# Edge stage in flush units of 256 edges with weight products made two tiles at a time, and graph convolutions normalised by a diagonal product

## What was changed

- The groups are padded to whole flush units of 256 edges: 72 flush units, 144 tiles. The accumulation on TensorE starts and stops every 2 tiles, and VectorE flushes every 2 tiles. Two main banks alternate; the fifth block has one bank (bank 2) for all units, handed over by a semaphore of its own.
- TensorE makes the weights of two tiles in a row, two tiles ahead, into four banks (3 to 6); the messages have four buffers and are made two tiles ahead. The edge network has one bank (7) in place of two, and its third step moves from the fourth turn to the third.
- The first layer of the edge network uses two products (high and low matrix) on half the rows, in place of one product on doubled rows; the doubled rows are no longer loaded.
- The six vector message blocks of a tile are one VectorE instruction of 768 elements in place of two of 384.
- In the convolutions VectorE makes a diagonal matrix of the inverse sums, and the transposition becomes a product with that diagonal; the GpSimd instruction is gone.

```diff
@@ -29,9 +29,11 @@
...
 NG = N // GW
-NU = E // UNIT + NG
+FUNIT = 2 * P
+NF = E // FUNIT + NG
+NU = NF * FUNIT // UNIT
 PAIRS = NU // 2
-assert NU == 2 * PAIRS
+assert NU == 2 * PAIRS and NF * FUNIT == NU * UNIT
 ACC_W = 640
...
@@ -502,12 +504,12 @@
...
-                    s.link(dve.tensor_scalar(sc_i[:, 0, :], ps[2][:, NG:2 * NG], float(UNIT - 1), None, ALU.add))
-                    s.link(dve.tensor_scalar(sc_i[:, 1, :], sc_i[:, 0, :], 9, None, ALU.logical_shift_right))
+                    s.link(dve.tensor_scalar(sc_i[:, 0, :], ps[2][:, NG:2 * NG], float(FUNIT - 1), None, ALU.add))
+                    s.link(dve.tensor_scalar(sc_i[:, 1, :], sc_i[:, 0, :], 8, None, ALU.logical_shift_right))
                     s.link(dve.tensor_copy(sc[:, 0, :], sc_i[:, 1, :]))
...
                     s.link(dve.tensor_tensor(sc[:, 2, :], sc[:, 1, :], sc[:, 0, :], ALU.subtract))
-                    s.link(dve.tensor_scalar(sc[:, 3, :], sc[:, 2, :], float(UNIT), -1.0, ALU.mult, ALU.add))
+                    s.link(dve.tensor_scalar(sc[:, 3, :], sc[:, 2, :], float(FUNIT), -1.0, ALU.mult, ALU.add))
                     s.link(dve.tensor_tensor(sc[:, 4, :], ps[2][:, 0:NG], sc[:, 3, :], ALU.add))
...
@@ -983,29 +985,31 @@
...
                 sem(n) for n in ("s_ln1a", "s_ln1ar", "s_ln1b", "s_ln1br", "s_ln2", "s_ln2r"))
-            s_w4, s_gate_pe, s_o2c = (sem(n) for n in ("s_w4", "s_gate_pe", "s_o2c"))
+            s_w4, s_gate_pe, s_o2c, s_flx = (sem(n) for n in ("s_w4", "s_gate_pe", "s_o2c", "s_flx"))
             STEPS, COPIES = 5, 7
-            STEP_AT = {0: 0, 1: 1, 3: 2, 4: 3, 6: 4}
+            STEP_AT = {0: 0, 1: 1, 2: 2, 4: 3, 6: 4}
...
                     def edges(u):
-                        return records.ap()[bass.ds(u * UNIT, UNIT), :].rearrange("(p t) k -> p t k", p=P)
+                        return records.ap()[bass.ds(u * UNIT, UNIT), :].rearrange("(h p t) k -> p h t k", h=UNIT // FUNIT, p=P)
...
                         for u in range(2):
-                            for copy in range(2):
-                                sp.dma_start(ra[:, b, :, copy, u, :], edges(p * 2 + u)[:, :, R_EF:R_Y]).then_inc(s_ra[b], 16)
+                            for h in range(UNIT // FUNIT):
+                                sp.dma_start(ra[:, b, h * FT:(h + 1) * FT, u, :], edges(p * 2 + u)[:, h, :, R_EF:R_Y])\
+                                    .then_inc(s_ra[b], 16)
...
                         for u in range(2):
-                            sp.dma_start(rb[:, b, u, :, :], edges(p * 2 + u)).then_inc(s_rl[b], 16)
+                            sp.dma_start(rb[:, b, u, :, :].rearrange("p (h t) k -> p h t k", h=UNIT // FUNIT), edges(p * 2 + u))\
+                                .then_inc(s_rl[b], 16)
...
                     sp.wait_ge(s_lows, 3)
-                    for group in range(8):
-                        u = group // 2 % 2
+                    for group in range(4):
+                        u = group // 2
                         sp.dma_start(wmA[group * 8:(group + 1) * 8, u * HID:(u + 1) * HID], wm1).then_inc(s_wm, 16)
...
@@ -1140,13 +1140,15 @@
...
                             for k in range(UT):
-                                mm = pe.transpose(ps[6][0:EFP, k * P:(k + 1) * P],
-                                                  ra[:, b, k, :, :, :].rearrange("p a u k -> p (a u k)"), ident[:, :])
+                                mm = pe.transpose(ps[MLP_BANK][0:EFR, k * P:(k + 1) * P],
+                                                  ra[:, b, k, :, :].rearrange("p u k -> p (u k)"), ident[:, :])
                         else:
-                            pe.wait_ge(s_mc, p * COPIES + min(step, 3))
+                            pe.wait_ge(s_mc, p * COPIES + step)
                             pe.sem_inc(s_gate_pe, 1)
-                            w, t = ((wmA_s[:, :], efT), (wmB[:, :], hA), (wmC[:, 0, :], hB), (wmC[:, 1, :], hB))[step - 1]
-                            mm = pe.matmul(ps[6 + step % 2][:, :], w, t[:, :], start=True, stop=True)
+                            ws, t = (((wmA_s[0][:, :], wmA_s[1][:, :]), efT), ((wmB[:, :],), hA),
+                                     ((wmC[:, 0, :],), hB), ((wmC[:, 1, :],), hB))[step - 1]
+                            for n, w in enumerate(ws):
+                                mm = pe.matmul(ps[MLP_BANK][:, :], w, t[:, :], start=(n == 0), stop=(n == len(ws) - 1))
                         mm.then_inc(s_m, 1)
...
@@ -1154,46 +1156,51 @@
...
                             pe.wait_ge(s_h3, p * 2 + u + 1)
-                        if not isinstance(p, int) or p * PT + i >= 2:
-                            pe.wait_ge(s_msg, p * PT + i - 1)
+                        if not isinstance(p, int) or p * PT + i >= 4:
+                            pe.wait_ge(s_msg, p * PT + i - 3)
                         for part in range(2):
-                            mm = pe.matmul(ps[4 + i % 2][:, :], h3[:, b, u, k * P:(k + 1) * P], wm4_s[part][:, :],
+                            mm = pe.matmul(ps[W_BANK + i % 4][:, :], h3[:, b, u, k * P:(k + 1) * P], wm4_s[part][:, :],
                                            start=(part == 0), stop=(part == 1))
...
-                        u, k = divmod(i, UT)
+                        unit, k = p * (PT // FT) + i // FT, i % FT
                         if k == 0:
-                            pe.wait_ge(s_fl, p * 2 + u + 1)
+                            pe.wait_ge(s_fl, unit + 1)
                         pe.wait_ge(s_msg, p * PT + i + 1)
...
                         pe.sem_inc(s_gate_pe, 1)
-                        rows, m = ohy[:, i % OHB, :, :], msg[:, i % 2, :, :]
-                        main, extra = ps[u], ps[2 + u]
+                        rows, m = ohy[:, i % OHB, :, :], msg[:, i % MSGB, :, :]
+                        main, extra = ps[i // FT % 2], ps[EXTRA_BANK]
                         lower = ((main, 0, 0, 0), (main, 1, 0, 2), (main, 2, 0, 3), (main, 3, 0, 4), (extra, 0, 1, 5))
...
                         for n in range(5):
+                            if n == 4 and k == 0:
+                                pe.wait_ge(s_flx, unit + 1)
+                                pe.sem_inc(s_gate_pe, 1)
                             bank, col, y, blk = lower[n]
                             pe.matmul(bank[0:GW, col * MUL:(col + 1) * MUL], rows[:, y, :], m[:, blk, :],
-                                      start=(k == 0 and n in (0, 4)), stop=(k == UT - 1 and n >= 3), skip_group_check=True)
+                                      start=(k == 0 and n in (0, 4)), stop=(k == FT - 1 and n >= 3), skip_group_check=True)
                             bank, col, y, blk = upper_[n]
                             mm = pe.matmul(bank[GW:P, col * MUL:(col + 1) * MUL], rows[:, y, :], m[:, blk, :],
-                                           start=(k == 0 and n == 0), stop=(k == UT - 1 and n == 4), skip_group_check=True)
+                                           start=(k == 0 and n == 0), stop=(k == FT - 1 and n == 4), skip_group_check=True)
                         mm.then_inc(s_sc, 1)
...
-                        for i in range(PT):
-                            if i < PT - 1:
-                                weights(p, b, i + 1)
-                            elif more:
-                                weights(p + 1, 1 - b, 0)
-                            if more and i in STEP_AT:
-                                edge_mlp(p + 1, turn, 1 - b, STEP_AT[i])
-                            scatter(p, i)
-
-                    pe.wait_ge(s_wm, 16 * 14)
+                        for i in range(0, PT, 2):
+                            for ahead in (i + 2, i + 3):
+                                if ahead < PT:
+                                    weights(p, b, ahead)
+                                elif more:
+                                    weights(p + 1, 1 - b, ahead - PT)
+                            for j in (i, i + 1):
+                                if more and j in STEP_AT:
+                                    edge_mlp(p + 1, turn, 1 - b, STEP_AT[j])
+                                scatter(p, j)
+
+                    pe.wait_ge(s_wm, 16 * 10)
                     pe.wait_ge(s_lows, 5)
...
@@ -1366,48 +1373,52 @@
...
-                        feat, w, out_ = sg[:, i, :], ps[4 + i % 2], msg[:, i % 2, :, :]
-                        dve.wait_ge(s_sc, p * PT + i + 1)
+                        feat, w, out_ = sg[:, i, :], ps[W_BANK + i % 4], msg[:, i % MSGB, :, :]
+                        if not isinstance(p, int) or p * PT + i >= MSGB:
+                            dve.wait_ge(s_sc, p * PT + i - MSGB + 1 + 2)
                         dve.wait_ge(s_sg[i], turn * 16 + 16)
...
                                           feat[:, None, 0:MUL].to_broadcast([P, 2, MUL]), ALU.mult)
-                        for part in range(2):
-                            ins = dve.tensor_tensor(out_[:, 2 + part * 3:5 + part * 3, :],
```

(127 more changed lines are left out.)

## The program it belongs to

```python
# layer 3, MUL = 128, HIDDEN = 64
h = edge_feats                                   # [E, 8]
for W in (W_mlp1, W_mlp2, W_mlp3):
    h = 1.679177 * silu(h @ W / sqrt(W.shape[0]))
w1, w2, w3, w4 = split(h @ W_mlp4 / sqrt(64), 4) # [E, 128] each
s0, s1 = x0[sender], x1[sender]                  # [E, 128], [E, 128, 3]
y0, y1 = edge_attrs[:, 0:1], edge_attrs[:, 1:4]
p1 = w1 * s0 * y0
p2 = (w2 * s0)[:, :, None] * y1[:, None, :]
p3 = w3[:, :, None] * s1 * y0[:, None, :]
p4 = w4 * einsum('eum,em->eu', s1, y1) / sqrt(3)
msg0 = segment_sum(concat([p1, p4]), receiver)
msg1 = segment_sum(concat([p2, p3]), receiver)
...
# layer 4, twice, 4 heads of 256
h = (x @ W).reshape(N, 4, 256)
e = leaky_relu(a_src[src] + a_dst[dst], 0.2)
e = exp(e - segment_max(e, dst)[dst])
alpha = e / (segment_sum(e, dst)[dst] + 1e-16)
out = segment_sum(alpha[:, :, None] * h[src], dst) + bias
```

## The kernel as it stood

| | before |
|---|---|
| median of 3 runs | 1224.33 us (1222.17 to 1224.92) |
| profiled execution: its own time, its span | 1222.91 us, 1221.2 us |
| busy over the span: PE, DVE, ACT, POOL | 1122.3, 699.0, 501.0, 507.4 us |
| 700 to 760 us (edge stage): PE, DVE, ACT, POOL busy | 60.00, 41.28, 39.22, 32.79 us |
| 1150 to 1221 us (second convolution, output): PE, DVE, ACT, POOL busy | 59.13, 34.96, 26.87, 12.30 us |
| granted clock of TensorE, 640 to 960 us | 1.00 |

### One profiled run, no edit

The page is one execution under the profiler, slowest core; times in us unless marked ns, Lnnn a source line. Parts: engine busy times, 40 slices in busy tenths (PEclk is TensorE's granted clock), DMA queues, the critical chain, the costliest instruction groups (busy, mean ns, idle before and its releaser), DMA issues. The chain is left out here.

```text
span 1221.2 us, 23337 instructions
## 1 busy us (share of the span) xinstructions
PE 1122.3 (92%) x7269; PEld 783.2 (64%) x7301; DVE 699.0 (57%) x1843; ACT 501.0 (41%) x1253; POOL 507.4 (42%) x417
## 2 busy tenths in 40 slices
PE   4999978899999999995699999999999978899888
PEld 2444467687878878874566666666666654764573
DVE  8759889643151241424467666766666657723653
ACT  3000079522130231321466666666666424721560
POOL 5777774050722804501455555555645201300220
PEclk9999989899999999997799999999999989999999
DMA  7100000210210211101556566565565320000000
GB/s 269 43 10 9 9 10 4 104 70 1 103 69 10 94 69 40 63 0 19 150 145 171 157 157 170 141 150 142 141 156 107 68 70 1 1 1 0 1 1 35
DMA packets 86267, 90.34 MB, mean 74 GB/s; under 512 B 56465, under 2 KB 59601, under 8 KB 85970
## 3 DMA queue, kind: packets, MB, share of 16 engines
q0 software_dynamic: 16896, 43.53, 13.6%
q1 hardware_dynamic: 69330, 46.30, 13.1%
HBM read 84.17 MB, written 5.64 MB: 74 GB/s over the span
## 5 line engine op out<-in xcount | busy, mean ns | idle before, releaser
L1178 PEld LDWEIGHTS bank<-msg,ohy 128*64 128x64 f32 x1600 | 172.4, 138 | 82.7 <-issue 82.7
L1071 POOL DMA_INDIRECT shared<-xup_dram,rb x160 | 152.2, 952 | 161.3 <-DVE msg L1377 83.7
L1178 PE MATMUL bank<-msg,ohy 128*64 128x128 f32 x1600 | 211.2, 280 | 6.8 <-DVE msg L1377 6.8
L1181 PE MATMUL bank<-msg,ohy 128*64 128x128 f32 x1600 | 211.3, 280 | 0.0
L1181 PEld LDWEIGHTS bank<-msg,ohy 128*64 128x64 f32 x1600 | 172.4, 138 | 0.0
L1272 ACT ACTIVATE ohy<-oh,rb 128x64 f32<-128x64 f32 x640 | 162.7, 334 | 4.2 <-PE bank L1181 2.5
L1377 DVE TENSOR_TENSOR msg<-bank,shared 128x384 f32<-128x384 f32 x320 | 161.5, 545 | 0.0
L292 POOL DMA_INDIRECT records<-rec,pos_i x128 | 137.0, 1070 | 41.1 <-issue 40.1
L1374 DVE TENSOR_TENSOR msg<-bank,shared 128x256 f32<-128x256 f32 x160 | 67.2, 420 | 111.5 <-PE bank L1160 101.3
L334 PE MATMUL bank<-ohs,ohd 128*128 128x512 bf16 x480 | 110.7, 382 | 4.5 <-DVE ohs L527 2.8
L1570 POOL TENSOR_SCALAR pn<-pc,ri 128x512 f32<-128x512 f32 x32 | 34.4, 1076 | 187.5 <-DVE ri L1627 182.3
(11 more groups left out here) (277 smaller groups left out, 2283.2 us busy)
## 6 DMA issues: line engine op xcount, KB each, us to landing
w_sb<-in_L_gnn_W_dram SPq DMA_DIRECT2D x12, 512.0 KB
stage<-in_L_gnn_Wq_dram SPq DMA_DIRECT2D x4, 1024.0 KB, 5.2
stage<-in_L_gnn_Wk_dram SPq DMA_DIRECT2D x4, 1024.0 KB, 7.2
stage<-in_L_gnn_Wv_dram SPq DMA_DIRECT2D x4, 1024.0 KB, 5.1
stage<-in_L_gnn_Wskip_dram SPq DMA_DIRECT2D x4, 1024.0 KB, 5.0
stage<-in_L_gnn_Wlin_dram SPq DMA_DIRECT2D x4, 1024.0 KB, 5.2
ra<-records SPq DMA_DIRECT2D x80, 32.0 KB
shared<-xup_dram,rb POOLq DMA_INDIRECT x160, 3.5
```

The lines of the kernel that those rows point to most:

```text
L1071: pool.indirect_dma_start(sg[:, i, :], None, xup_dram.ap()[:, :], bass.IndirectOffsetOnAxis(ap=rb[:, b, u, k, R_SRC:R_SRC + 1].bitcast(I32 ...
L1178: pe.matmul(bank[0:GW, col * MUL:(col + 1) * MUL], rows[:, y, :], m[:, blk, :], start=(k == 0 and n in (0, 4)), stop=(k == UT - 1 and n >= ...
L1181: mm = pe.matmul(bank[GW:P, col * MUL:(col + 1) * MUL], rows[:, y, :], m[:, blk, :], start=(k == 0 and n == 0), stop=(k == UT - 1 and n == ...
```

## A guess before measuring

The prediction took TensorE to bound the edge stage. Gains of 37 (tile count), 17 (inside a tile) and 11 us (convolutions) sum to 65 us, so 1224 - 65 = 1159 us, range 1136 to 1183 us.

## On the chip

Change in run time: -4.3%.

The changed kernel takes 1170.69 us (median of 4 runs, 1169.46 to 1173.63), the kernel before 1223.98 us beside it; the ratio is 0.957 (95% interval 0.9549 to 0.9591). It is 53 us faster; 65 us had been forecast, with a range of 1136 to 1183 us.

The account below looks back on a forecast made before the run.

Parts of the forecast that it names:

- 37 from the tile count: Edge stage: padding groups to 256 edges instead of 512 leaves 144 tiles for 160; 16 tiles at 2.33 us save 37 us.
- 17 from the order of the products: Inside an edge-stage tile: fewer changes between scatter and weight products take 0.12 us off each of 144 tiles, 17 us.
- 11 from the convolutions: Convolutions: a VectorE diagonal replaces GpSimd's normalising; half of TensorE's 21.6 us of waits counted as gain, 11 us.
- TensorE being busy without a gap at 2.33 us a tile: Edge stage: TensorE bounds it, 2.33 us a tile, about 373 us for 160 tiles, with no gap for another engine.
- a short wait for the next activations: Edge-stage tile: a short wait for the next edge weights, not sized separately, already netted into the 0.12 us a tile.
- VectorE would not take over: Edge stage: despite flushes every second tile, +0.17 us, VectorE stays near 1.9 us a tile against 2.2.
- the strongest case on the other side: Edge stage: doubled flushes and single extra bank chain TensorE to VectorE, 2.65 us a tile, about 1233 us; slower given 0.03.
- VectorE would be near its limit: Convolutions: with the diagonal, perhaps 0.2 us, VectorE is close to the limit, so only half of 21.6 us counts.

## Afterwards

### Why the prediction was nearly right

The forecast was a gain of 65 us: 37 from the tile count, 17 from the order of the products, 11 from the convolutions. Measured were 53. All three terms were too high, the first by only 1 us, and the last rested on a wrong ground.

The main cause of the gain is the tile count. Padding the eight groups to 256 edges instead of 512 leaves 144 tiles for 160, and a tile costs TensorE the same either way: with the 512-edge units alone put back, the edge stage was 36.0 us longer (362.57 against 326.54 us), the profiled execution too, and the kernel about 30 us slower by the timed ratios, in executions with a higher mean granted clock. The forecast had 37 us for it, from TensorE being busy without a gap at 2.33 us a tile. This step stands.

The order of the products inside a tile had been priced at 17 us, 0.12 us off each of 144 tiles, a short wait for the next activations included. Apart from that wait the size was right: the row of four weight products took 1.04 us for two tiles (the forecast said about 1.1), which saves 0.78 us in a pair of units (8 tiles), two scatters in a row save 0.42 us, and the second first-layer product costs 0.23 us. That is 0.97 us a pair, just 0.12 us a tile, before the wait. The mis-sized term is the wait. The row brings TensorE to the next pair's first weight products only two scatters after the network step that feeds them, and ScalarE's two passes and GpSimd's 1.27 us instruction take longer: the scatters end, and TensorE stands 0.68 us more (0.62 us as the trace's own wait). This happens in 17 of the 18 pairs, since the last has no next one, and costs 12 us in all. What is left is 0.31 us a pair, 6 us. The stage without the count shrank by 9.9 us (372.45 to 362.57 us with 512-edge units). The 4 us beyond the steady pairs lie in the first pair (22.34 to 21.42 us, partly at the lower granted clock, 0.5 of full) and the last (14.44 to 11.25 us). The last pair has fewer weight products to make, since they run two tiles ahead, so a part of this is work moved in front of the stage; no run took these 4 us apart.

Two runs carry this. With that network step moved one turn earlier the wait fell from 8.1 to 0.3 us in 13 pairs and the stage was 6.0 us shorter, half of what the wait had cost. The other half went because the moved step cuts a row of two scatters: by the starts the scatters, the weight products and the network of a pair take 0.34 us more together. With the weight products made one tile at a time the wait was gone too, but a pair took 18.90 us for 18.36 and the stage was 8.6 us longer. The two-tile row is a gain with a wait attached.

That VectorE would not take over, although it flushes twice as often, was right. It was busy 45.9 of 60 us, and in 240 us it waited 49.4 us for TensorE before its flushes. The wide message instruction, 948 ns in place of two of 545, brought nothing by itself: with it split in two again the kernel took 1170.47 us, against 1170.69. So the strongest case on the other side, a chain from TensorE to VectorE at every second tile at 2.65 us a tile, did not arise; a tile took 2.30 us, and with flushes every fourth tile a pair still took the same 18.36 us. Sizes of such VectorE instructions can be told beforehand: the Trainium skill, in "VectorE: DVE Perf Modes", section "The TRN2 errata — SBUF-src ops pay a fixed extra latency per instruction", gives the time of a float32 tensor_tensor add of N elements as (N + 151) / 0.96 ns. Estimated by that rule 384 and 768 elements take 557 and 957 ns; the multiplications in these traces, with one operand in PSUM, took 545 and 948, so it agrees within about 2%.

For the convolutions 11 us were forecast, half of TensorE's 21.6 us of waits for GpSimd, on the ground that VectorE would be near its limit. The change in this part alone measured 6.5 us (4.7 to 8.4) in the kernel before, and with GpSimd's normalising put back into the changed kernel it was about 5 us slower. That half of 21.6 came as near to this as it did is luck. Nearly all of the waits went (21.6 to 2.5 us), and VectorE was not at its limit (34.95 of 41.30 us in the middle of the second convolution, TensorE 40.85). TensorE's own work took the place of its waits. What the forecast left out is that a float32 product with a diagonal is two records where the transposition with the identity was one: turning a block of probabilities, four products of 128 x 128, went from 0.44 to 0.89 us on TensorE, 32 x 0.45 = 14 us of new work. In the second convolution by itself the waits before turning shrank by 9.0 us, turning took 7.0 us more and the feature products behind it 1.0 us less, which makes the 3.0 us. With the turning made a transposition again, and the division left out, the kernel was 10 us faster than the changed one. The Trainium skill, in "FP8 and Floating Point Precision", section "TensorE Precision Notes", has true float32 at four passes through the array. The traces agree for products: a 512-column float32 step held TensorE for 0.95 us with its break, a reduced-precision one for 0.23 us. A float32 transposition did not cost as much as a product here (0.11 against 0.22 us).

A last difference stood in no term: up to its first scatter product the changed kernel took 2.5 us longer in its profile (604.37 against 601.85 us), with 50.0 us at the lower granted clock in that stretch for 43.1; no run took this apart. In the two profiled executions the whole is then 36.0 us of tiles, 9.9 us of order and 8.9 us of convolutions (7.0 us where the clock was alike), less these 2.5 us.

### What to carry to other kernels

Where an engine is busy without a gap, count the units of work first: the padding granularity of the groups was worth about two thirds of this gain (36 of 53 us by the stage) and could be read off before any overlap was thought about. When products are moved earlier on the bounding engine, redo the deadline of every operand that another engine makes in between; here two scatters (2.3 us) had to cover 2.6 us of ScalarE and GpSimd work plus the signals. And a float32 transposition was half the price of a float32 product of the same shape, so an operation folded into it by a product was not free. Where such a deadline is missed, try the feeding step a turn earlier: it gave 8 us more here.

### What the runs showed of the hardware

- A float32 transposition of 128 x 128 held TensorE 0.11 us, the float32 product of the same shape 0.22 us (0.44 and 0.89 us for four), both at a granted clock of 1.00.
- A change of product kind on TensorE had a price, at a granted clock of 1.00: the scatter behind a tile's weight products began 0.33 us after the last of them, where in a row of four the next weight product began after 0.23 us. The first two scatter products behind the weight products or the network lay 0.16 us apart instead of 0.11.
- A VectorE multiplication of 768 elements from PSUM and SBUF, each operand repeated along an axis of its own, took 948 ns, against 545 for one of 384 elements with one operand repeated: 403 ns for the 384 more, 1.05 ns each.
- At the lower granted clock (0.5) the scatter products of one side followed each other by 0.21 us, at 1.00 by 0.11 us.
